# Loads of rows and stores of results issued by ScalarE, four buffers for results and fetched rows, and a new order behind attention

## The edit

ScalarE instead of SyncE issues the loads of rows from the fifth unit on, right behind the turned rows' copy (for unit 10 after a wait for all sends of the second group), and the stores of results, each one ScalarE step behind the copy that made the result. Results have four buffers instead of two, and so have fetched rows. The normalisation of chunk 7's rows is put behind the 14th of GpSimd's 24 last sends instead of behind the last, and four of these sends wait for nothing of the ring instead of one. The shared expert of chunk 2 comes behind unit 9 instead of ahead of unit 8, that of chunk 3 ahead of unit 14, that of chunk 4 behind unit 17; combines and output rows get other places in the order. `ln2_power` runs two chunks behind the fetches instead of one.

```diff
--- before.py
+++ after.py
@@ -161,11 +161,12 @@
             V[:, :, :, :, :].rearrange("p b t k d -> p (b t k d)")[:, 0:UB * 3 * F])]
         x_blk = [pool_f[:, 0, :], pool_f[:, 1, :], kflat[:, 2 * UB * 3 * F:2 * UB * 3 * F + HALF], kflat[:, 2 * UB * 3 * F + HALF:2 * UB * 3 * F + 2 * HALF]]
         x_scaled = [osb[:, 0, :], osb[:, 1, :], aT[:, :]]
-        gathered = queries[:, :, :, :].bitcast(F32)
+        gathered = [queries[:, n, :, :].bitcast(F32) for n in range(2)] + [osb[:, :, :], x_res[:, :, :]]
         pflat = probs[:, :, :, :].rearrange("p a h s -> p (a h s)")
         xT_blk = pflat[:, 0:2 * HALF].rearrange("p (u s) -> p u s", u=2)
         acc = [buf[:, n, :] for buf in (x_tok, xT) for n in range(2)] + [qk[:, n, m, :] for n in range(2) for m in range(2)]
-        y_blk = pflat[:, 2 * HALF:4 * HALF].rearrange("p (u s) -> p u s", u=2)
+        y_blk = [pflat[:, 2 * HALF:3 * HALF], pflat[:, 3 * HALF:4 * HALF], pflat[:, 11 * HALF:12 * HALF], a_tok[:, 0, :]]
+        YD, GD = len(y_blk), len(gathered)
         silu = pflat[:, 4 * HALF:7 * HALF].rearrange("p (u s) -> p u s", u=3)
         hid = pflat[:, 7 * HALF:11 * HALF].rearrange("p (u s) -> p u s", u=4)
 
@@ -179,7 +180,7 @@
         g_a = a_tok[:, :, :].rearrange("p h s -> p (h s)")
         g_scores, g_probs, g_pT, g_V = (pflat[:, n * S:(n + 1) * S] for n in range(4))
         g_stat = test[:, 4:8]
-        g_part, g_acc, g_out = y_blk[:, 0, :], y_blk[:, 1, :], xT_blk[:, 0, :]
+        g_part, g_acc, g_out = y_blk[0], y_blk[1], xT_blk[:, 0, :]
 
         ps = ctx.enter_context(nc.psum_tensor("ps", [P, 8, HALF], F32))
         bank = [ps[:, n, :] for n in range(8)]
@@ -211,8 +212,8 @@
         ring_ready, ring_by_dve, ring_by_act = sem("ring_ready"), sem("ring_by_dve"), sem("ring_by_act")
         unit_rows_loaded = [sem(f"unit_rows_loaded{n}") for n in range(AHEAD)]
         blocks_loaded = [sem(f"blocks_loaded{n}") for n in range(AHEAD)]
-        results_stored = [sem("results_stored0"), sem("results_stored1")]
-        results_gathered = [sem("results_gathered0"), sem("results_gathered1")]
+        results_stored = [sem(f"results_stored{n}") for n in range(YD)]
+        results_gathered = [sem(f"results_gathered{n}") for n in range(GD)]
         combined = sem("combined")
         var_ready, xn_ready = sem("var_ready"), sem("xn_ready")
         gap_ready, gexp_ready = sem("gap_ready"), sem("gexp_ready")
@@ -275,7 +276,7 @@
 
 
         LAST = NCH - 1
-        shared_before = {0: 0, 4: 1, 8: 2, 12: 3, 15: 4}
+        shared_before = {0: 0, 4: 1, 10: 2, 14: 3}
         work = []
         for u in range(UNITS):
             if u in shared_before:
@@ -286,10 +287,10 @@
             work += [("dense", c, e) for e in range(E)] + [("shared", c)]
         FIRST_UNITS = GROUPS[0][3] // UB
 
-        LAST_STEPS = {0: "o", 1: "a", 2: "wo", 7: "x", 9: "lg"}
-        COMBINE_AFTER = {17: [0], 20: [1], 23: [2], 25: [3], 30: [4], len(work): [5, 6]}
+        LAST_STEPS = {0: "o", 1: "a", 2: "wo", 6: "x", 8: "lg"}
+        COMBINE_AFTER = {16: [0], 19: [1], 22: [2], 25: [3], 29: [4], 33: [5], len(work): [6]}
         FINISH_ORDER = list(range(NCH))
-        ROWS_AT = [21, 24, 26, 31] + [len(work)] * 4
+        ROWS_AT = [23, 26, 29, 32] + [len(work)] * 4
 
         ring = {}
 
@@ -440,10 +441,6 @@
                     block_reg.append(sp.value_load(block_e[0:1, j:j + 1], min_val=0, max_val=E - 1))
 
             def load_rows(u):
-                if u >= AHEAD:
-                    sp.wait_ge(ring_ready, ring["T", "unit", u - AHEAD][0])
-                if u == FIRST_UNITS:
-                    sp.wait_ge(rows_sent[1], 2 * (GROUP - GROUPS[0][1]) * CT * 16)
                 sp.dma_start(x_blk[u % AHEAD].rearrange("p (k d) -> p k d", k=UB),
                              sorted_dram[u * HALF:(u + 1) * HALF, :].rearrange("(k p) d -> p k d", p=P)).then_inc(unit_rows_loaded[u % AHEAD], 16)
 
@@ -514,13 +511,8 @@
             sp.wait_ge(slots_ready, 4)
             for u in range(UNITS):
                 if u + AHEAD < UNITS:
-                    load_rows(u + AHEAD)
                     load_weights(u + AHEAD)
-                if u < 10:
-                    load_registers(4)
-                sp.wait_ge(ring_by_act, ring["dn", "unit", u][2])
-                sp.dma_start(result_dram[u * HALF:(u + 1) * HALF, :].rearrange("(k p) d -> p k d", p=P),
-                             y_blk[:, u % 2, :].rearrange("p (k d) -> p k d", k=UB)).then_inc(results_stored[u % 2], 16)
+                load_registers(4)
             for i, c in enumerate(FINISH_ORDER):
                 sp.wait_ge(out_ready, i + 1)
                 sp.dma_start(out_half[c], by_tile(acc[c])).then_inc(stored, 16)
@@ -611,7 +603,7 @@
             def send(k, begun, n):
 
                 for s in range(2):
-                    if n + 2 * s:
+                    if n > 0:
                         pool.wait_ge(begun, n + 2 * s)
                     pool.indirect_dma_start(out=sorted_dram, out_offset=bass.IndirectOffsetOnAxis(ap=slots[:, s, k:k + 1], axis=0),
                                             in_=xn[:, k // CT, tok(k % CT)], in_offset=None,
@@ -620,14 +612,14 @@
             def fetch(c):
 
                 rows = [b1 * P for c0, c1, b0, b1 in GROUPS if c0 <= c < c1][0]
-                if c >= 2:
-                    pool.wait_ge(combined, c - 1)
+                if c >= GD:
+                    pool.wait_ge(combined, c - GD + 1)
                 for s in range(2):
                     for t in range(CT):
                         pool.wait_ge(ring_ready, fetch_after(c, s * CT + t))
-                        pool.indirect_dma_start(out=gathered[:, c % 2, s, tok(t)], out_offset=None, in_=result_dram[0:rows, :],
+                        pool.indirect_dma_start(out=gathered[c % GD][:, s, tok(t)], out_offset=None, in_=result_dram[0:rows, :],
                                                 in_offset=bass.IndirectOffsetOnAxis(ap=slots[:, s, c * CT + t:c * CT + t + 1], axis=0),
-                                                bounds_check=rows - 1, oob_is_err=False).then_inc(results_gathered[c % 2], 16)
+                                                bounds_check=rows - 1, oob_is_err=False).then_inc(results_gathered[c % GD], 16)
 
             nc.gpsimd.memset(mhalf, -0.5).then_inc(consts_done, 1)
             nc.gpsimd.memset(ebase, float(np.e)).then_inc(consts_done, 1)
@@ -693,21 +685,26 @@
                     for k in range(2):
                         send(k, exp_done, 2 * (TPC * c + 28 + 2 * k))
             pool.wait_ge(slots_ready, 3)
-            for k in range(GROUPS[0][1] * CT, GROUP * CT):
-                send(k, ring_ready, 3 * (k - GROUPS[0][1] * CT))
-            ln1_rows(LAST)
+            first = GROUPS[0][1] * CT
+            for k in range(first, GROUP * CT):
+                send(k, ring_ready, 3 * (k - first - 1))
+                if k == first + 6:
+                    ln1_rows(LAST)
             gap_power(LAST)
-            for u in range(2):
-                pool.wait_ge(results_stored[u], 16 * FIRST_UNITS // 2)
-            fetch(0)
-            for c in range(1, GROUP):
+
+            def units_stored(n):
+                for buf in range(YD):
+                    pool.wait_ge(results_stored[buf], 16 * len(range(buf, n, YD)))
+
+            units_stored(FIRST_UNITS)
+            for c in range(GROUP):
                 if c == GROUPS[1][0]:
-                    for u in range(2):
-                        pool.wait_ge(results_stored[u], 16 * UNITS // 2)
+                    units_stored(UNITS)
                 fetch(c)
-                ln2_power(c - 1)
-            ln2_power(GROUP - 1)
-            ln2_power(LAST)
+                if c >= 2:
+                    ln2_power(c - 2)
+            for c in range(GROUP - 2, NCH):
+                ln2_power(c)
 
             pool.wait_ge(side_kept, numbers["flag", 0])
             fits = pool.value_load(flag[0:1, 0:1], min_val=0, max_val=P)
@@ -784,8 +781,20 @@
                     last = nc.scalar.activation(acc[c][:, tok(t)], acc[c][:, tok(t)], ACT.Identity, bias=shift2[c][:, t:t + 1], scale=rstd2[c][:, t:t + 1])
                 last.then_inc(out_ready, 1)
 
+            def load_rows(u):
+
+                if u == FIRST_UNITS:
+                    act.wait_ge(rows_sent[1], 2 * (GROUP - GROUPS[0][1]) * CT * 16)
+                act.dma_start(x_blk[u % AHEAD].rearrange("p (k d) -> p k d", k=UB),
+                              sorted_dram[u * HALF:(u + 1) * HALF, :].rearrange("(k p) d -> p k d", p=P)).then_inc(unit_rows_loaded[u % AHEAD], 16)
+
+            def store_results(u):
+                act.wait_ge(ring_by_act, ring["dn", "unit", u][2])
+                act.dma_start(result_dram[u * HALF:(u + 1) * HALF, :].rearrange("(k p) d -> p k d", p=P),
+                              y_blk[u % YD].rearrange("p (k d) -> p k d", k=UB)).then_inc(results_stored[u % YD], 16)
+
             act.wait_ge(pv_done, TILES)
-            rows_done = 0
```

(16 more changed lines are left out.)

## The program it belongs to

```python
x = _layernorm(x + attention(x), axis=-1)      # 16 heads of 8, scores times a decay by distance
x = _layernorm(x + ffn(x), axis=-1)
# ffn: 8 experts of 128 -> 2*128 -> 128, the best 2 of each token, and one shared expert of width 256
logits = x @ w_router
top_logits, top_idx = jax.lax.top_k(logits, TOPK)
scores = jax.nn.softmax(top_logits, axis=-1)
...
    h1 = permuted * m @ fc1_w[e]
    proj, gate = jnp.split(h1, 2, axis=-1)
    out_perm = out_perm + jax.nn.silu(proj) * gate @ fc2_w[e]
...
shared = jax.nn.silu(hidden_states @ gate_w) * (hidden_states @ up_w) @ down_w
return moe_out + shared
```

## The kernel as it stood

| what | before |
|---|---|
| time, median of 3 runs | 713.33 us (712.28 to 713.75) |
| the profiled execution | 716.93 us, span 715.1 us |
| busy share over the span: PE / ACT / DVE / POOL | 90% / 76% / 43% / 41% |
| 560 to 580 us: PE busy, granted clock, DMA share | 16.06 us, 0.93, 0.81 |
| 580 to 600 us | 19.34 us, 0.99, 0.83 |
| 600 to 620 us | 18.34 us, 1.00, 0.85 |
| 620 to 640 us | 10.71 us, 0.74, 0.74 |
| 640 to 660 us | 19.36 us, 1.00, 0.41 |
| 660 to 680 us | 18.61 us, 1.00, 0.24 |

### Profiler output for the unedited kernel

The page is one execution under the profiler, slowest core; times in us unless marked ns, Lnnn a source line. Parts: engine busy times, 40 slices in busy tenths (PEclk is TensorE's granted clock), DMA queues, the critical chain, the costliest instruction groups (busy, mean ns, idle before and its releaser), DMA issues.

```text
span 715.1 us, 12836 instructions
## 1 busy us (share of the span) xinstructions
PE 640.4 (90%) x4723; PEld 286.4 (40%) x4723; DVE 304.6 (43%) x972; ACT 546.3 (76%) x638; POOL 292.6 (41%) x281
## 2 busy tenths in 40 slices
PE   4787999998999999999999999999999979859940
PEld 2322333332333333333333333333336868756520
DVE  2552423453344344434454452433363332146863
ACT  2666899997999999899999999999995423324312
POOL 0819454430550244055014545540204720577771
PEclk9999999998999999999999999999999999979985
DMA  5337996553267244426623584343226778954221
GB/s 158 120 115 237 379 397 223 192 165 117 90 224 238 98 168 146 159 89 220 224 95 132 187 282 128 123 143 101 74 78 203 243 235 249 276 162 117 59 76 46
DMA packets 77283, 121.02 MB, mean 169 GB/s; under 512 B 7008, under 2 KB 52512, under 8 KB 77216
## 3 DMA queue, kind: packets, MB, share of 16 engines
q1 hardware_dynamic: 72960, 112.56, 47.8%
q0 software_dynamic: 3584, 7.35, 3.4%
q10 hardware_dynamic: 672, 0.25, 0.1%
HBM read 71.37 MB, written 50.33 MB: 170 GB/s over the span
## 4 chain that ended last, share of the span: by engine, by line
PE 67%; DMA 10%; DVE 7%; POOL 5%; ACT 3%; SPq 3%; issue 3%; ACTq 0%; POOLq 0%; DVEq 0%
PE ps L908 26%; PE ps L892 17%; DMA queries<-stack_dram 5%; PE ps L834 4%; PE ps L1033 4%; PE ps L1028 4%; ACT probs L774 3%; DMA stack_dram<-stage 2%; PE ps L1042 2%; PE ps L925 1%; PE ps L957 1%; PE ps L954 1%; DMA queries<-result_dram,slots 1%; SPq L418 1%; DMA keys<-sorted_dram 1%
## 5 line engine op out<-in xcount | busy, mean ns | idle before, releaser
L774 ACT ACTIVATE probs<-ps 128x1024 f32<-128x1024 f32 x512 | 480.1, 1043 | 38.6 <-DVE ps L1359 28.4
L908 PE MATMUL ps<-probs,V 128*18 128x512 f32 x2048 | 274.0, 608 | 0.8 <-ACT probs L774 0.4
L892 PE MATMUL ps<-queries,keys 32*128 32x512 f32 (+3 forms) x1408 | 180.2, 412 | 14.9 <-DMA queries<-stack_dram 9.6
L1359 DVE TENSOR_TENSOR ps<-ps,cpk 128x256 f32<-128x256 f32 x256 | 101.6, 429 | 137.9 <-PE ps L892 137.0
L892 PEld LDWEIGHTS ps<-queries,keys 32*128 32x128 f32 x1408 | 91.6, 184 | 158.8 <-ACT probs L774 97.2
L576 POOL TENSOR_TENSOR stage<-qk,rows_sb 128x512 fp32r<-128x512 f32 x32 | 40.8, 1275 | 138.6 <-DVE qk L1206 133.3
L616 POOL DMA_INDIRECT sorted_dram<-xn,slots x56 | 54.8, 978 | 68.5 <-ACT probs L774 35.2
L628 POOL DMA_INDIRECT queries<-result_dram,slots x56 | 57.0, 1017 | 44.7 <-DMA result_dram<-probs 26.4
L908 PEld LDWEIGHTS ps<-probs,V 128*18 128x18 f32 x2048 | 34.6, 96 | 56.8 <-issue 40.8
L1479 DVE TENSOR_TENSOR probs<-probs,ps 128x512 f32<-128x512 f32 x42 | 28.5, 687 | 53.2 <-PE ps L1028 22.8
L803 ACT ACTIVATE probs<-ps 128x512 f32<-128x512 f32 x42 | 24.8, 599 | 28.8 <-PE ps L1033 23.5
(11 more groups left out here) (181 smaller groups left out, 574.2 us busy)
## 6 DMA issues: line engine op xcount, KB each, us to landing
stack_dram<-stage SPq DMA_DIRECT2D x60, 512.0 KB, 6.8
keys<-stack_dram SPq DMA_DIRECT2D x30, 512.0 KB
queries<-stack_dram SPq DMA_DIRECT2D x30, 512.0 KB
keys<-stack_dram SPq DMA_DIRECT2D x30, 256.0 KB
keys<-expert_dram SPq DMA_DIRECT2D x36, 192.0 KB, 3.5
sorted_dram<-y_pre SPq DMA_DIRECT2D x1, 4608.0 KB, 19.1
result_dram<-probs SPq DMA_DIRECT2D x18, 256.0 KB, 2.6
rows_sb<-expert_dram SPq DMA_DIRECT2D x20, 192.0 KB
```

The costliest lines, as they stand in the source:

```text
L774: nc.scalar.activation(probs[:, m % 3, 2 * j:2 * j + 2, :], ps[:, 2 * s:2 * s + 2, :], ACT.Exp, scale=SCALE).then_inc(exp_done, 1)
L892: last = mm(bank[2 * s + i][:, lo:hi], keys[rows, u, kt // CT, v, tok(kt % CT)], queries[rows, u, v, lo:hi], start=True, stop=True)
L908: last = mm(bank[OUT_BANK][32 * i:32 * i + 2 * (HD + 1), :], V[:, c // 2 % 2, kt, k + i, half * (HD + 1):(half + 2) * (HD + 1)], probs[:, ...
L1359: tt(d, d, diag_fix.unsqueeze(1).to_broadcast([P, 2, P]), ALU.mult).then_inc(diag_done, 1)
```

## Expected

The prediction took GpSimd's dense chain of 56 fetches, started by unit 9's store, to set the end. Gains of 11, 5.5 and 1.8 us, together 18, less 5 given back, left 13: 700.3 us, range 694.5 to 706.5.

## Measured

The kernel now needs 1.1% less time.

The changed kernel takes 706.87 us (median of 4 runs, 702.95 to 708.20) against 713.54 us (4 runs) of the kernel before beside it. The ratio is 0.9892 with a 95% interval of 0.9842 to 0.9941: faster by 6.7 us by the medians, about half of the 13 us forecast. The median lies 0.4 us above the range's upper end of 706.5; the ratio, put on the 713.33 us that the forecast started from, gives 705.6 us, inside it.

What follows compares the result with a forecast made beforehand.

Steps and rivals of the forecast that it cites:

- The delay from unit 9's result to its store: Behind unit 9: ScalarE issues the store about 2.5 us after the result, instead of SyncE's 8 us; 5.5 us saved.
- unit 9's result was to come 11 us earlier: On TensorE behind attention: unit 9's result, kept at 601.85 before, comes some 11 us forward.
- TensorE's wait of 3.73 us for the last chunk's normalised rows: On TensorE ahead of unit 9: this 3.73 us wait ends, as the rows now come amid the sends.
- about 2 us of slower matmuls behind it: TensorE's first matmuls after the normalised rows took 0.87 us against 0.60 elsewhere; about 2 us in all to win.
- a shared expert pair (5.2 us) moved behind unit 9: On TensorE: one pair, 3.60 us of up projection plus its down projection, follows unit 9 instead of preceding it.
- about 1 us of other waits: On TensorE ahead of unit 9: about 1 us of waits for rows, counted into the 11 us.
- ScalarE's wait for the sends: On ScalarE before it loads unit 10: a wait of about 3 us for the sends, a cost against the gain.
- a lump given back: 5 us taken off for busy DMA engines, fetches overlapping weights, ScalarE's wait for the sends, and fetches paced by the ring.
- The sum: From attention's end to the last fetch: all gains together 18 us, less 5 us given back, leaving 13 us.
- The last 5 us of the sum: The 5 us given back for transfers, ScalarE's wait and the ring between attention's end and the last fetch.
- One power step less ahead of the last fetch: In the new order, one power step (1.8 us) less stands ahead of the last fetch.
- The rival: ScalarE becomes the bound: ScalarE needs over 4.5 us a unit against TensorE's 3.1; unit 9 no earlier, 717 us; slower got chance 0.04.

## Looking back

### Why the prediction was half right

Forecast were 13 us less, 700.3 us with a range of 694.5 to 706.5; measured were 706.87 us against 713.54, a ratio of 0.9892 (0.9842 to 0.9941).

**The main cause of the faster time** is that the first of GpSimd's 56 fetches starts 10.0 us earlier, counted from the end of attention (61.2 us instead of 71.2), and the chain of fetches behind it keeps its length (81.0 us before, 81.4 after, from the first to the last). Of the 10.0 us, 4.3 come from unit 9's result, kept earlier, and 5.7 from the way from the kept result to the first fetch. Two parts of the change carry the gain. With the stores of results given back to SyncE alone, the first fetch came 5.5 us later, the stage behind attention was 6.8 us longer and the ratio to the kernel before was 0.9982 instead of 0.9892. With the shared expert of chunk 2 put back ahead of unit 8 alone, the first fetch came 2.8 us later, the chain of fetches was 4.6 us longer, the stage 6.4 us longer and the ratio 0.9968. The two sum to more than the whole gain of 8.6 us, so they are not independent. No run puts back the sends, the buffers or the earlier normalised rows alone; what these are worth is read from the trace only.

**The delay from unit 9's result to its store: right in size, in part by luck.** It was to save 5.5 us, with an issue 2.5 us behind the result. From the kept result to the first fetch it went from 12.1 us (601.85 to 613.92) to 6.3 us (595.73 to 602.06), 5.7 us saved. The issue alone came 7.8 us sooner (8.6 us behind the result before, 0.85 us after), and 2.0 us of that were lost again, since the store took 5.5 us from issue to the first fetch instead of 3.5 (DMA share 0.83 in that time, against 0.62). Two errors cancel in the 5.5. The Trainium skill says in "DMA: Bandwidth & Descriptors", section "Issuing engines are not separate DMA queues", that transfers issued by different engines run on the same 16 DMA engines and that a second issuer saves only the time of starting a transfer, which it calls usually small beside the transfer itself. The trace agrees that the landing does not become faster: it became slower. But the time won, 7.8 us, is more than the landing's 5.5 us, because it was the wait behind SyncE's other work and not the 0.38 us of one issue.

**The step that failed: unit 9's result was to come 11 us earlier, and came 4.3 us earlier.** The 11 us were the end of TensorE's wait of 3.73 us for the last chunk's normalised rows, about 2 us of slower matmuls behind it, a shared expert pair (5.2 us) moved behind unit 9, and about 1 us of other waits. These add up to 12, not 11.

First, the pair was counted too high. TensorE runs an item's down projection behind the next item's up projection. Unit 9's down projection (the last row of each pair below) stood behind unit 10's up projection before, and behind the shared expert's up projection after:

```profile
598.70 1.95 PE L1028 MATMUL ps<-probs,keys 128*128 128x128 f32 x16
600.48 1.06 PE L1042 MATMUL ps<-keys,probs 128*128 128x128 f32 x8
```

```profile
591.20 3.60 PE L1047 MATMUL ps<-xnT,stage 128*128 128x512 f32 x8
594.64 1.05 PE L1056 MATMUL ps<-keys,probs 128*128 128x128 f32 x8
```

So the shared up projection did not move behind unit 9's result. What left the way to it was the shared down projection (1.79 us) and unit 10's up projection (1.79) with one group of turned rows (0.44), 4.0 us instead of 5.2. With the shared expert put back alone, unit 9's result came 3.5 us later, which fits.

Second, and larger: the wait for the normalised rows went, but another as costly took its place. Before, the wait of 3.73 us was followed by three groups that took 4.3 us from start to start instead of 2.7, 5.4 us in all. The prediction put ScalarE's wait for the sends at 3 us within a lump given back, and did not follow it through the ring. ScalarE stood 6.05 us, TensorE 3.30 us behind it, and the matmuls of the next 7 us ran at the lower clock level: the granted clock was 0.77 between 575 and 590 us, and the four groups from 576.78 to 583.95 us took 7.2 us from start to start, where such groups take 3.9 us at the upper level (0.89, 0.82, 0.44 and 1.79 us). That is 3.2 us more, so 6.5 us in all. With the other small waits of before, about 1.2 us, 6.6 us went and 6.5 us came: of the gain forecast for the normalised rows nothing is left, and the 4.3 us that remain are about the 4.0 us of work that left the way. The two steps, 1.2 and 6.5 us, are the difference between 12 and 4.3. "TensorE: Matmul & The Clock Gate" of the Trainium skill, Part 1, gives the two levels, 1.2 and 2.4 GHz; with sixteen matmuls at 3.62 and at 1.95 us the trace agrees.

**Yet that wait was not the only bound.** With the two loads of rows moved behind it, so that nothing stood for the sends, unit 9's result came no earlier (54.6 us instead of 54.8), because TensorE then stood 1.54 and 2.87 us for weights. The prediction counted SyncE's lateness only for the store, and gave the weights that SyncE issues no wait of their own. They do come late: four register loads (2.2 us) and a unit's four issues (about 2 to 3 us) make one unit about every 5 us, before and after, while TensorE needs 3.1 us for a unit (0.44, 1.79 and 0.89) and 5.2 us for a shared pair (3.44 and 1.79). With SyncE's register loads left out as well (units from the ninth on then take other experts' weights, in transfers of the same number and size), the result came at 48.2 us, 10.9 us earlier than in the kernel before. Two waits of nearly the same length had covered each other. That this is the 11 us of the prediction is in part luck: on TensorE it is 4.0 us of work and 6.6 us of waits and low clock.

**The sum would have been short even then.** With both waits gone the stage was only 2.4 us shorter than in the changed kernel, though unit 9's result was 6.6 us earlier. The store took 8.5 us from its issue to the first fetch, with the DMA engines full (share 1.01), so the first fetch came only 3.6 us earlier. TensorE then stood 10.00 us for chunk 0's combine, which waits for chunk 0's fetches, and fetches waited for their places in the ring. The first fetch ties the ring in every kernel measured: the matmul behind chunk 0's combine starts 19.0 to 20.6 us after it, and TensorE stood for it 7.85 us before and 2.34 us after the change. So time won on TensorE ahead of that point pays only as far as it moves the first fetch. Whether another place for this combine would win time was not run. The last 5 us of the sum, which the prediction gave back to the transfers and the ring, were the right kind of cost; in the measured kernel it is 2.0 us of landing for the store, 1.1 us more from the last fetch's issue to the combine (3.65 instead of 2.60), and the gap of 2.05 us in the chain.

**One power step less ahead of the last fetch (1.8 us): there, and used up.** The chain of fetches did not become shorter, because that gap of 2.05 us, where 0.30 us are usual, came in: the ring stood for chunk 0's combine, and a fetch waited for its place.

**The rival: ScalarE becomes the bound, and the time is 717 us.** ScalarE did not become the bound by the rate of its work: its issues took 0.37 to 0.53 us as a rule, not 1.45, and units that nothing held up went through in 3.1 us. What cost time was one wait in its order. The time ended on the forecast's side of the kernel before, by the median 0.4 us outside the range. Summed from attention's end: first fetch 10.0 us earlier, chain 0.3 us longer, landing of the last fetch 1.1 us longer, 8.6 us in all; forecast were 13. The difference between the two profiled executions, 10.4 us, holds 1.8 us from attention; whether the four sends that now run within attention have a part in it is open, since other executions scatter as much.

### What to carry to other kernels

A transfer moved to an engine that computes takes its wait along: ask of each wait in front of a moved issue how long it is at that place, and who stands behind that engine, before the saved issue time is counted. In a list of work that runs in a pipeline, look in the trace for what really stands ahead of the step that matters: an item moved behind another can keep half of its work ahead of it. When an issuing queue is late, add up its whole period for one step, register loads too, and compare it with the period of the engine it feeds; taking away the two cheapest of its items does not bring it under. Two waits of about the same length can cover each other, so that removing either alone shows nothing, and only both together show what lies behind.

### What the runs showed of the hardware

- A load of one number into a register of SyncE costs little by itself (0.27 us, and 0.15 us for the operation behind it), but with the gaps between them four take 2.2 us, more than the 1.9 us from the first to the end of the last of four issues of 192 KB transfers (0.33 us each, with gaps between them).
- With the DMA engines full (share 1.01 over that time, 321 GB/s), a store of 256 KB had 8.5 us from its issue to the fetch that waited for it, against 5.5 us at a share of 0.83 in the changed kernel and 3.5 us at 0.62 in the kernel before.
- Attention's end scattered between 538.5 and 542.7 us over eight profiled executions whose attention is almost the same, more than some of the effects looked for here. Times counted from that point agreed in sign and order with the ratios where these could tell kernels apart.
